# The seam between routed blocks and shared pairs: last results biased by VectorE, two pairs loaded through the gathered rows' buffers

## The edit

Five things are changed, all around the end of stage B.

1. For the last two blocks (34 and 35) VectorE reads the result from PSUM, adds the bias and writes it to SBUF (`result_biased`): block 34 to `yb`, block 35 to the second half of `hb`. ScalarE's copy and GpSimd's add of these blocks go; GpSimd's indirect store of them waits only for `yb_sb` and `dest_ready`.
2. `NEAR` is 8 in place of 6: pairs 6 and 7 are loaded through the places of `xg` too, each as soon as the low part of pair q-2 has been made. `cx_rest` holds 8 pairs in place of 10.
3. ScalarE makes the high part of pair 4 at the end of step BLOCKS-2 (before: BLOCKS-1), that of pair 5 within step BLOCKS.
4. VectorE makes the low part of pair 4 within step BLOCKS-1 ahead of `hidl`, that of pair 5 within step BLOCKS behind `hidl`; both were at the end of their step.
5. TensorE computes the first half of pair 4's hidden layer ahead of the last block's transposes, and the second half ahead of the last block's result matmuls; before, the first half stood ahead of the last result and the second half behind it.

```diff
-    NEAR = EARLY + 2
+    NEAR = EARLY + 4
...
+        def late_yb(j, a):
+            return yb[:, 0, a, :] if j == BLOCKS - 2 else hb[:, a, F:2 * F]
...   (SyncE)
+            for q in range(EARLY + 2, NEAR):
+                sp.wait_ge(S["c_lo"], q - 1)
+                load_normed(q)
             sp.wait_ge(S["yb_ps"], BLOCKS)
             sp.dma_start(sw2_whole[:], ...)
             for q in range(NEAR, PAIRS):
...   (GpSimd)
-                    for a in range(halves_of(j)):
+                    late = s.r is None and j.offset >= BLOCKS - 2
+                    for a in range(0 if late else halves_of(j)):
                         nc.gpsimd.tensor_tensor(yb[:, j.mod(2), a, :], yb[:, j.mod(2), a, :], row_of(y_bias, experts[a]),
                                                 ALU.add).then_inc(S["yb_biased"], 1)
...
-                        wait_apart(pool, S["yb_biased"], 2 * j.v + a + 1)
+                        if not late:
+                            wait_apart(pool, S["yb_biased"], 2 * j.v + a + 1)
...
-                            in_=yb[:, j.mod(2), a, :], in_offset=None).then_inc(y_stored[j.mod(2)], 16)
+                            in_=late_yb(j.offset, a) if late else yb[:, j.mod(2), a, :],
+                            in_offset=None).then_inc(y_stored[j.mod(2)], 16)
...   (ScalarE)
                     copy(hidh[:, j.mod(2), :, 0:n * P], rows_of(B_HT[:], n)).then_inc(S["hid_hi"], 1)
+                if s.r is None and s.offset == BLOCKS:
+                    c_high(EARLY + 1)
...
-                if (s - 2).of(BLOCKS):
+                if (s - 2).of(BLOCKS - 2):
                     j = s - 2
...
-                if s.r is None and s.offset in (BLOCKS - 1, BLOCKS):
-                    c_high(EARLY + s.offset - BLOCKS + 1)
+                if s.r is None and s.offset == BLOCKS - 2:
+                    c_high(EARLY)
...   (VectorE)
+            def result_biased(j):
+                dve.wait_ge(S["yb_ps"], j + 1)
+                dve.wait_ge(S["y_bias_loaded"], 16)
+                if j == BLOCKS - 2:
+                    dve.wait_ge(y_stored[0], 16 * sum(halves_of(At(n)) for n in range(0, j, 2)))
+                for a, e in enumerate(experts_of(dve, At(j))[0:halves_of(At(j))]):
+                    last = nc.vector.tensor_tensor(late_yb(j, a), B_YB[:, a * C:(a + 1) * C], row_of(y_bias, e), ALU.add)
+                last.then_inc(S["yb_sb"], 1)
...   (step: behind hb<-bank,h_bias)
+                if s.r is None and s.offset == BLOCKS - 1:
+                    c_low(EARLY)
...   (step: behind hidl)
+                if s.r is None and s.offset == BLOCKS:
+                    c_low(EARLY + 1)
...   (step: behind dest_ring)
+                if s.r is None and s.offset in (BLOCKS, BLOCKS + 1):
+                    result_biased(s.offset - 2)
...
-                if s.r is None and s.offset in (BLOCKS - 1, BLOCKS):
-                    c_low(EARLY + s.offset - BLOCKS + 1)
...   (TensorE)
-                    c_hidden(s, 2 if s == EARLY else 0, 4)
+                    c_hidden(s, 0, 4)
...   (step: ahead of the transposes of block s-1)
+                if s.r is None and s.offset == BLOCKS:
+                    c_hidden(EARLY, 0, 2)
...
                     pe.wait_ge(S["hid_lo"], j.v + 1)
+                    if s.r is None and j.offset == BLOCKS - 1:
+                        c_hidden(EARLY, 2, 4)
                     wait(pe, S["yb_sb"], j.v)
-                    if s.r is None and j.offset == BLOCKS - 1:
-                        c_hidden(EARLY, 0, 2)
...
-            for s in range(EARLY, PAIRS + 2):
+            for s in range(EARLY + 1, PAIRS + 2):
                 shared_step(s)
```

## What the kernel has to compute

```python
x = x + xattn(layernorm(x), ctx, Wq, Wk, Wv, Wp, bp)        # x: (32, 128, 256) float32
h = layernorm(x)
a, b = split(h @ sw1 + sb1)                                  # the shared expert, 256 -> 2*256 -> 256
shared = (silu(a) * b) @ sw2 + sb2
topk_probs, topk_idx = top_k(softmax(h @ gate_w + gate_b), 2)   # 8 experts
a, b = split(h @ rw1[e] + rb1[e])                            # each routed expert e, same sizes
routed = sum over the two chosen e of prob_e * ((silu(a) * b) @ rw2[e] + rb2[e])
x = x + shared + routed
```

## The kernel as it stood

| what | value |
|---|---|
| time, median of 3 runs | 431.44 us (430.98 to 432.71) |
| the profiled execution: its own time, its span | 431.98 us, 430.2 us |
| busy share PE, DVE, ACT, POOL | 96%, 78%, 57%, 53% |
| PE busy in 355 to 360, 360 to 365, 365 to 370 us | 5.00, 3.48, 4.13 us |
| PE busy in 370 to 375, 375 to 380, 380 to 390 us | 5.00, 3.50, 10.00 us |
| DVE busy in 380 to 390, 390 to 400, 400 to 410 us | 7.86, 10.00, 10.00 us |
| DMA share in 370 to 375, 375 to 380, 390 to 400 us | 0.79, 0.97, 1.05 |
| POOL bias add (line 639), one of 71 | 737 ns |
| POOL indirect store (line 644), one of 71 | 978 ns |
| ACT copy of a result from PSUM (yb, line 660), mean | 593 ns |

### One profiled run, no edit

The page is one execution under the profiler, slowest core; times in us unless marked ns, Lnnn a source line. Parts: engine busy times, 40 slices in busy tenths (PEclk is TensorE's granted clock), DMA queues, the critical chain, the costliest instruction groups (busy, mean ns, idle before and its releaser), DMA issues.

```text
span 430.2 us, 11420 instructions
## 1 busy us (share of the span) xinstructions
PE 411.3 (96%) x2995; PEld 376.3 (87%) x2997; DVE 335.7 (78%) x1012; ACT 245.9 (57%) x577; POOL 227.1 (53%) x276
## 2 busy tenths in 40 slices
PE   4999999999999989789999999999999998899997
PEld 4899999999999989568888888888888887889996
DVE  3877888888787778578877787777777776479995
ACT  3587877777777863634444444544444444366662
POOL 8511665655656676804666666666666667700000
PEclk9999999999999999999999999999999999999999
DMA  8355675665655544452333333333333332589934
GB/s 258 113 195 184 189 233 173 206 212 165 201 173 164 186 143 158 126 170 78 100 99 100 111 107 110 110 98 98 98 98 98 111 111 88 169 323 387 362 126 140
DMA packets 48602, 68.52 MB, mean 159 GB/s; under 512 B 6597, under 2 KB 33615, under 8 KB 48440
## 3 DMA queue, kind: packets, MB, share of 16 engines
q1 hardware_dynamic: 40424, 48.77, 35.5%
q0 software_dynamic: 6480, 17.77, 12.2%
q10 hardware_dynamic: 1664, 1.58, 1.2%
HBM read 39.83 MB, written 28.26 MB: 158 GB/s over the span
## 4 chain that ended last, share of the span: by engine, by line
PE 85%; DMA 4%; ACT 3%; DVE 3%; issue 2%; POOL 2%; SPq 1%; DVEq 0%; ACTq 0%; POOLq 0%
PE bank L1334 72%; PE bank L1360 12%; POOL sorted_x L611 2%; DMA sorted_x<-xn,slot_ring 1%; DMA cx_rest<-normed 1%; DMA xg<-sorted_x 1%; DMA wstage<-in_L_xattn_Wk 1%; PE bank L1444 1%; ACT xgh L660 1%; ACT yh L660 1%; DVE qmean L927 0%; DVE cTl L921 0%; PE bank L1352 0%; ACT xn2T L660 0%; ACT v L660 0%
## 5 line engine op out<-in xcount | busy, mean ns | idle before, releaser
L639 POOL TENSOR_TENSOR yb<-yb,y_bias 128x256 f32<-128x256 f32 x71 | 51.1, 737 | 55.5 <-ACT yb L660 55.4
L644 POOL DMA_INDIRECT routed<-yb,dest_ring x71 | 69.5, 978 | 17.8 <-issue 11.2
L611 POOL DMA_INDIRECT sorted_x<-xn,slot_ring x64 | 63.4, 991 | 20.2 <-issue 17.2
L868 ACT ACTIVATE hb<-hb 128x256 f32<-128x256 f32 x71 | 29.3, 413 | 74.5 <-DVE hb L1293 74.5
L1334 PE MATMUL bank<-rw1h,xgl 128*128 x142 | 59.2, 417 | 0.6 <-DVE xgl L1281 0.4
L1293 DVE TENSOR_TENSOR hb<-bank,h_bias 128x512 f32<-128x512 f32 x71 | 49.0, 691 | 12.8 <-PE bank L1334 11.9
L1334 PE MATMUL bank<-rw1h,xgh 128*128 x142 | 56.2, 396 | 0.0
L1334 PE MATMUL bank<-rw1l,xgh 128*128 x142 | 56.1, 395 | 0.0
L1334 PE MATMUL bank<-rw2h,hidl 128*128 x142 | 42.7, 301 | 0.6 <-issue 0.6
L1281 DVE TENSOR_TENSOR xgl<-bank,xgh 128x512 fp32r<-128x512 f32 (+1 forms) x36 | 24.6, 683 | 21.0 <-ACT xgh L660 21.0
L1334 PE MATMUL bank<-xgh,sw1l 128*128 128x256 f32 x128 | 38.3, 299 | 2.5 <-DVE xgl L1079 1.8
(11 more groups left out here) (222 smaller groups left out, 1316.2 us busy)
## 6 DMA issues: line engine op xcount, KB each, us to landing
xg<-sorted_x SPq DMA_DIRECT2D x71, 129.0 KB, 2.1
yg<-routed SPq DMA_DIRECT2D x16, 512.0 KB, 11.0
xr<-in_x SPq DMA_DIRECT2D x16, 256.0 KB, 2.7
wstage<-in_L_ffn_rw SPq DMA_DIRECT2D x16, 256.0 KB, 2.7
normed<-xn2T SPq DMA_DIRECT2D x16, 256.0 KB, 2.8
out<-yg SPq DMA_DIRECT2D x15, 256.0 KB, 2.4
cx<-in_ctx SPq DMA_DIRECT2D x14, 256.0 KB, 2.9
cx_rest<-normed SPq DMA_DIRECT2D x10, 256.0 KB, 5.7
```

The lines of the kernel that those rows point to most:

```text
L611: nc.gpsimd.indirect_dma_start(out=sorted_x, out_offset=bass.IndirectOffsetOnAxis(ap=slot_ring[:, q.mod(2), n:n + 1], axis=0), in_=xn2[:, ...
L639: nc.gpsimd.tensor_tensor(yb[:, j.mod(2), a, :], yb[:, j.mod(2), a, :], row_of(y_bias, experts[a]), ALU.add).then_inc(S["yb_biased"], 1)
L644: nc.gpsimd.indirect_dma_start(out=routed, out_offset=bass.IndirectOffsetOnAxis(ap=dest_ring[:, j.mod(4), a:a + 1], axis=0), in_=yb[:, j.m ...
L868: nc.scalar.activation(hb[:, a, 0:F], hb[:, a, 0:F], ACT.Silu).then_inc(gated[a], 1)
```

## Measured

Run time went down by 0.67%.

| | before | after |
|---|---|---|
| median of 12 runs each | 432.36 us (430.98 to 433.56) | 429.70 us (427.81 to 431.21) |
| ratio | | 0.9933, 95% interval 0.9913 to 0.9952 |
| the profiled execution: its own time, its span | 431.98, 430.2 us | 430.37, 428.6 us |

A forecast was written before the change was run, and what follows sets the result against it. TensorE was taken to bound the kernel, 96% busy, with VectorE as second limit. Gaps of 3.9 us, less 0.3 and 0.2, gave 3.4 us: 431.4 to 428.0 us, 8 times in 10 between 426.9 and 429.6.

The forecast's parts named there:

- TensorE's gaps, 3.9 us of them, less 0.3 that stays: TensorE's four idle gaps at the seam, 360 to 378 us, get fillers; 0.3 us stays for block 34's result.
- The gap for the last block's transposes: TensorE's 1.1 us wait ahead of those transposes; the first half of pair 4's hidden layer was to fill it.
- the one for pair 6: TensorE's 1.5 us wait until pair 6 has come by DMA and been split; earlier loads were to remove it.
- the one for block 34's result: TensorE's 0.7 us wait for ScalarE's copy; pair 4's second half was to cover it, leaving 0.3 us.
- the 0.6 us of issue: TensorE's gap behind the last block's transposes; the first half of pair 4's hidden layer was to cover it.
- The forecast's 3.6: The time TensorE was to gain at the seam, ahead of the 0.2 us taken off for VectorE.
- Routed results back about 3 us sooner: Loads of routed results, issued at 381.0 us behind the last scatter, were to come about 3 us forward.
- 0.5 MB less of pairs: Less pair data in the queues, counted among the causes of the loads coming about 3 us forward.
- VectorE has about 1 us of room, so little is lost: VectorE, busy from 390 to 410 us, makes low parts about 1 us ahead of use; loss only 0.2 us.
- docked them by 0.2: The 0.2 us taken off because VectorE's run comes only about 3 us forward, less than TensorE's 3.6.
- The way to the other side: VectorE's extra reads and register loads delay last results and scatters, holding up TensorE: 432.0 us; chance of slower 0.03.

## Afterwards

### Why the prediction was right in its direction, and where its sum was off

Forecast: 3.4 us less, 428.0 us. Measured: 2.9 us less (2.1 to 3.8), at the same base 428.6 us. The main cause of the gain: the seam, the end of the routed blocks, had two limits of nearly the same length: TensorE's own work with its waits, and the return of the routed results with VectorE's run behind it. The change moved both. From the start of block 34's transposes to the end the kernel took 66.42 us before and 63.47 after, 2.95 less. With pairs 6 and 7 loaded late again only 1.66 us of that stayed (1.1 in the timed runs, 0 to 2.2); with the last two results made by ScalarE and GpSimd again only 0.58 us (1.0 in the timed runs, 0 to 1.9). With the early loads alone the end was held by the return of the routed results instead: 1.43 us less in the trace, but in the timed runs the same as before within what can be measured (ratio 0.9992).

**TensorE's gaps, 3.9 us of them, less 0.3 that stays: mis-sized.** The gap for the last block's transposes and the one for pair 6 went as forecast, and the one for block 34's result fell from 0.7 to 0.2 us. But the forecast let the first half of pair 4's hidden layer cover the 0.6 us of issue as well, and 0.54 us of it stayed. It is the load of the experts' numbers into registers. It stands in TensorE's program behind the transposes, and they wait for VectorE's product, which was there only 0.4 us before the filler ran out (365.45 and 365.86 us in the trace of after). With that load put ahead of the filler the gap went. Another 0.3 us came new, ahead of pair 4's result, for the low part that VectorE now makes behind block 35's result. Some 1.0 us stayed in all, not 0.3. The 3.9 us were too small as well: the list counts idle time from the modelled end of a matmul, 0.28 us behind its start, while matmuls in a run start every 0.12 us, so each listed wait is some 0.16 us longer than listed. By this estimate there were 4.5 us of gaps before and 1.3 are left, 3.2 us less, which is what TensorE gains where VectorE is out of its way (66.42 us to 63.22, with the low parts made ahead of the weighting). The forecast's 3.6 came as near as it did because one error made up for part of the other.

**Routed results back about 3 us sooner: mis-sized, 1.9 us.** The last scatter was issued 2.4 us sooner, counted from block 34's transposes. Three bias adds go, not the two that were counted (two halves of block 34 and the one of block 35), with the waits for the copies: from block 33's last scatter to the last of all it took 6.58 us before and takes 3.80 after. That gave 2.8 us, and 0.4 us of it went again, as block 33's last scatter went out later (7.07 us after block 34's transposes, before 6.68). But the first load of the results followed the last scatter 7.24 us later, where it had been 6.67. That 0.5 MB less of pairs stood in the queues was counted as a help; the traces show no clear one. With the old path of the results this time was 6.67 us with ten late loads and 6.46, 6.55 and 6.82 in three kernels with eight; with the new path it was 6.95 us with ten, and 7.24 in after, 6.95 and 7.26 in two more kernels with eight. Why it isn't shorter stays open; in after the last scatter follows the first of the late loads by 1.75 us, before by 3.89, and whether that is the reason no run tests. That transfers of the pairs and scatters run in each other's way fits the landing times of after: a median of 2.8 us for the 13 scatters issued from 345 us on, but 7.2 us for the last one. The Trainium skill ("DMA: Bandwidth & Descriptors", section "Queues, rings and completion order") says that each DMA engine takes turns between the queues it has work for, packet by packet; the long landing, at a DMA share of 0.99 from 375 to 380 us, agrees.

**VectorE has about 1 us of room, so little is lost: the room was right, its consequence was not followed to the end.** From the first weighting to the end it took 41.25 us before and 40.24 after: 1.01 us of room, all used up. The same 40.23 to 40.24 us came out with the early loads alone, with the old path of the last results and with TensorE's register load put ahead, wherever the weighting began, whereas with pairs 6 and 7 loaded late again it was 41.21. So the return of the results sets the end of after: 1.94 + 1.01 = 2.95 us. The forecast took TensorE's 3.6 us and docked them by 0.2, because 3 us sooner and 1 us of room are more than 3.6; with 1.94 in place of 3 the shorter of the two sums was this one. With the low parts made ahead of the weighting TensorE's last delay of 0.31 us went and 0.25 us were won, so the two limits were 0.3 us apart.

**The way to the other side** (VectorE's added reads delay scatters and results until nothing is left) did not come: in after GpSimd issues the last scatters one behind another, 1.26 to 1.56 us apart, and none waits for a result of VectorE, and putting the two results' work on VectorE brought the last scatter forward by 2.8 us against the old path. A little of it is there: the 0.4 us that block 33's last scatter lost. The scatter issued 1.2 us after block 34's transposes takes 1.32 us of GpSimd in after and 0.98 before, and it is now that VectorE makes pair 4's low part. All six kernels with that low part moved show 1.31 or 1.32 us, the two without it 0.98; why it is so no run shows.

### What to carry to other kernels

Where a busy engine has a few idle stretches, list what else would end at nearly the same time before adding them up: the gain is the smallest that any limit allows, by what it was moved and the room it had, and a part that gives little alone may be needed by the others. Measure each kernel's trace from a point just ahead of the change; the 1.4 us that unchanged code moved between two executions is half of the gain. A filler covers a register load only if that load can be issued while the filler still runs, so put the load ahead of whatever waits for a semaphore.

### What the runs showed of the hardware

- TensorE's granted clock fell once, in the execution with the old results and the low parts ahead: 0.52 and 0.62 in the two windows behind a wait of 2.1 us, so for much of them the lower of the two levels, 1.2 GHz in place of 2.4. The same wait of 2.1 us, in the same place, passed at a granted clock of 1.00 in the kernel with the old results alone. What made the difference isn't known. The same 372 matmuls took 53.07 us with this fall and 51.55 in a kernel without it, so it cost 1.5 us.
- VectorE instructions with both inputs in SBUF ended late beside GpSimd's bias adds. The low part of a shared pair (`xgl` from `xg` and `xgh`) takes 0.68 us elsewhere. Seven of the eight traces have one that was started while the two adds of block 33 ran, or just ahead of them: it took 0.88 to 2.17 us and ended 0.56 us behind the end of the adds each time (in after from 367.05 to 368.30 us, the adds to 367.74; with the early loads alone from 365.25 to 367.42, the adds to 366.86). In the eighth, that of before, it is `dest_ring` of block 34 that took 1.95 us in place of 0.15 and ended with the adds (364.48 + 1.42 = 365.90). With one input in PSUM no such delay shows: `hidl` of block 35 took 0.42 us in after, from 366.53 us, beside the adds, and 0.41 before, behind them.
